# Attention scores: a node's value kept in SBUF by its run's place and spread to edges inside the pass, in place of a scatter and a setup stage

## The chip, the cores and the metric

One NeuronCore of one Trainium2 chip runs one program, launched once. The metric is the device time of that program in microseconds (us), the median of three runs.

## The reference

Four layers of a graph network over 12,500 nodes of 128 features and 200,000 edges, sorted by destination. Each layer gathers per edge, sums per destination node and ends with a residual and a layer norm. The change is in the fourth, a graph attention with 4 heads of 32:

```python
q = (x @ Wq).reshape(n, H, D); k = (x @ Wk).reshape(n, H, D); v = (x @ Wv).reshape(n, H, D)
scores = einsum('ehd,hd->eh', q[src], a_q) + einsum('ehd,hd->eh', k[dst], a_k)
scores = where(scores >= 0, scores, 0.2 * scores)
scores = scores + sum(q[src] * edge_embed_table[edge_type], axis=-1)
m = maximum(segment_max(scores, dst), -100)
ex = exp(scores - m[dst]); alpha = ex / (segment_sum(ex, dst)[dst] + 1e-10)
out = segment_sum(alpha * v[src], dst) @ Wout + bout
```

The second term of `scores` depends on the destination alone: four numbers per node, one per head. They are called kd here.

## The kernel before

Edges are held as 1,568 tiles (`NT`) of 128 (`TE`). Within a tile, edges of one destination are neighbours and form a run; `rank_T` gives each edge its run's number in the tile. Nodes are held as 98 columns of 128, taken in 14 windows (`NWIN`) of 7 columns (`WB`).

**The stages, in order.** Setup (edge lists, ranks, a search of each node's first edge; `keys` and `starts_d` are written to DRAM). `node_table("L0 messages")`, a pass and sums for layer 0, `node_layer("L0")`; `message_pass`, `node_layer("L1")`; `edge_pass("E2")`, `node_table("L2a")`; `edge_pass("E3")`, `node_layer("L2b")`; `attention_setup`, `attention_pass`, `attention_border`, `node_layer("L3")`. Each stage is one or more blocks; a block ends when all engines have ended. Within a block each engine has its own queue, written out by hand, with semaphores between them.

**`node_table("L0 messages")`.** SP loads 14 windows of x (L742), then waits for group numbers, reads them into registers (L846) and clears 100 row groups of `by_source` (L850). ScalarE's queue clears `kd_edge` in DRAM, 3.3 MB, at the stage's start (L923).

**`node_layer("L2b")`.** POOL gathers 98 columns of sums by indirect DMA (L1069). Per window k, VectorE adds and scales (`update`, two windows ahead), ScalarE applies relu (L1163), VectorE adds x and takes statistics (L1246 to L1251), copies window k-1's products to the table (L1272 to L1274) and forms the scale (L1257, L1258); ScalarE writes the normed rows (L1172), TensorE turns them (L1118), ScalarE copies them out (L1177), TensorE multiplies by Wv and the score weights (L1125, L1127). kd is kept in `kd_node`. After its gathers POOL scatters kd to each node's first edge in `kd_edge` (98 indirect DMAs, L1076).

**`attention_setup`.** Three blocks: kd rows, marks and edge types are loaded; POOL gathers the first kd of each row of tiles (13 indirect DMAs, L2138) while `kd_edge` is read back (L2152); VectorE holds each value over its run with a scan, TensorE turns it, VectorE copies it to `kd_T` and makes three masks `kind_T` from the edge types (13 rounds).

**`attention_pass`.** 98 halves of 16 tiles. In each, POOL gathers 16 tiles of table rows (L2235) into one of three buffers; VectorE's index copy for the buffer's next use comes after its last read of it (L2287, L2293). VectorE forms the scores (L2262 to L2271), TensorE turns them (L2306), VectorE scans for run maxima (L2277 to L2281), ScalarE takes exp, TensorE turns back (L2312, L2313), ScalarE and VectorE form the messages, TensorE sums them per run (L2322), ScalarE empties PSUM (L2341) and SP stores. SP:

```python
sp.wait_ge(c["z_ready"].sem, c["z_ready"].at(2 * i + s + 1))
load(i + 1, s)
sp.wait_ge(evacuated[0].sem, evacuated[0].at(8 * (2 * i + s + 1)))
sp.dma_start(runs3_view[:, halves(i, s), :], sums[:, s, :, :]).then_inc(stored[s].sem, 16)
```

The source pass of layer 0 already reads 8 run places of `tile_place` into SP registers (L1478) for 8 DMAs (L1481).

Of the kernel before, what the change touches and what calls it, by code (L numbers as in the profile page):

```python
# [5 lines left out]
ALU = mybir.AluOpType  # L6
# [80 lines left out]
def build(nc, a, out, ctx):  # L87
# [32 lines left out]
    kd_edge = dram("kd_edge", [NCH * TE * TE + NPAD, H])  # L120
    kd_rows = dram("kd_rows", [NPAD, H])
# [5 lines left out]
    kd_node = sb("kd_node", [NP, NW, H])  # L127
# [10 lines left out]
    first_edge = sb("first_edge", [NP, NW])  # L138
    place = sb("place", [NP, NW], I32)
    tile_place = sb("tile_place", [1, NT + 2 * HB], I32)  # L140
    spot = sb("spot", [NP, NW], I32)
# [189 lines left out]
    with nc.Block() as block:  # L331
# [43 lines left out]
        def _(sp):  # L375
# [3 lines left out]
            setup_dma.close(32)  # L379
# [134 lines left out]
    tile_total = sb("tile_total", [NP, NW], at=work)  # L514
    tmp_n = sb("tmp_n", [NP, NW], at=work)
    spare = sb("spare_rows", [NP, NW], at=work)
# [10 lines left out]
    with nc.Block() as block:  # L527
        @block.gpsimd
        def _(pool):
# [4 lines left out]
            nc.gpsimd.iota(spare[:, :], pattern=[[NP, NW]], base=NCH * TE * TE, channel_multiplier=1,  # L534
                           allow_small_or_imprecise_dtypes=True)
# [29 lines left out]
        def _(dve):  # L565
# [67 lines left out]
            with dve.Fori(0, NPAIR - 1) as i:  # L633
# [31 lines left out]
                                                 ALU.add, ALU.add))  # L665
            ch.link(nc.vector.scalar_tensor_tensor(tmp_n[:, :], tmp_n[:, :], -PAD_PLACE, in_tile[:, :], ALU.add, ALU.add))
# [5 lines left out]
            ch.link(nc.vector.reciprocal(dinv[:, :], tmp_n[:, :]))  # L672
            ch.link(nc.vector.tensor_tensor(tile_f[:, :], first_edge[:, :], spare[:, :], ALU.subtract))
            ch.link(nc.vector.tensor_tensor(tile_f[:, :], tile_f[:, :], present[:, :], ALU.mult))
            ch.link(nc.vector.tensor_tensor(tile_f[:, :], tile_f[:, :], spare[:, :], ALU.add))
            nc.vector.tensor_copy(spot[:, :], tile_f[:, :])
# [93 lines left out]
    def node_table(kind, x_in, tab_in, tab_out):  # L770
# [12 lines left out]
        NID = -(-NGROUP // 128)  # L783
        if messages:
# [43 lines left out]
        with nc.Block() as block:  # L828
            @block.vector
            def _(dve):  # L830
                if messages:

                    nc.vector.memset(rows_in[:, NW - 1, :], 0.0).then_inc(c["dve_setup"].sem, 1)

        with nc.Block() as block:
            @block.sync
            def _(sp):
                if messages:
                    sp.wait_ge(c["dve_setup"].sem, c["dve_setup"].at(1))
                for k in range(NWIN):  # L840
                    load_nodes(sp, rows_in[:, columns(k), :], source, k, nodes_in[k].sem)
                if messages:
# [35 lines left out]
            def _(pe):  # L878
# [34 lines left out]
                for k in range(NWIN):  # L913
                    if k + 1 < NWIN:
                        turn(k + 1)
                    product(k)

            @block.scalar
            def _(act):
                if messages:  # L920

                    rest = NCH * TE * H // TE
# [70 lines left out]
    def node_layer(kind, x_in, x_out, tab_in, tab_out, sums_in=None):  # L993
# [28 lines left out]
        def agg_of(k):  # L1022
            return agg[:, columns(k), :]
# [1566 lines left out]
```

## Time and profile before

| | |
|---|---|
| median of three runs | 12303.88 us (12298.0 to 12304.43) |
| the profiled execution | 12299.52 us, span 12297.8 us |
| TensorE, VectorE busy | 6434.9 us (52%), 5113.8 us (42%) |
| ScalarE, POOL busy | 3021.6 us (25%), 8422.7 us (68%) |
| DMA | 1474.86 MB, mean 120 GB/s |

Times in a profile row are us from the span's start, then us of duration; "x4" merges four instructions. What stands in brackets is the idle time before and what ended it. "L12 <- X: a, b, c" means that line 12 waited for X, a us in total, b times, c us at the longest. A row of stretches gives its length, then the busy us (instructions) of TensorE, its weight loads, VectorE, ScalarE and POOL, the granted TensorE clock (1 is full speed), the DMA share and GB/s.

### The profile page before, as it was taken

The numbers are of one execution on the slowest core, as the hardware profiler recorded it, in microseconds if no ns is written. First come the engines' busy times: TensorE is split into PE (matmuls) and PEld (weight loads), VectorE is DVE, ScalarE is ACT, GpSimd is POOL, SyncE is SP. The second block draws the span as 40 slices with busy tenths as digits, with TensorE's granted clock in tenths as the row PEclk, the third lists the DMA queues.
The fourth block names the chain that finished last, engine by engine and source line by source line (L and its number), as shares of the span: only waits on it lengthen the run. The fifth ranks groups of instructions, "written<-read, shape, count | busy, mean of one in ns | idle before, by whom it ended". The sixth has DMA issues, their size and how long they took to land. (4 is left out here: it accounts for less than half of the span.)

```text
span 12297.8 us, 148773 instructions
## 1 busy us (share of the span) xinstructions
PE 6434.9 (52%) x33894; PEld 4891.3 (40%) x33894; DVE 5113.8 (42%) x16719; ACT 3021.6 (25%) x5509; POOL 8422.7 (68%) x9102
## 2 busy tenths in 40 slices
PE   1366666678699999953333333333333423333333
PEld 1243334378555555543333333333333313333332
DVE  6355556554466665642222222222222423334345
ACT  4122222211555444531111110111111202222223
POOL 3677777744177777757777776777777657777773
PEclk6688888899899999965555555555555556666665
DMA  5733333366344444443333333333333433333333
GB/s 189 169 105 104 104 104 104 104 219 228 98 136 131 133 135 131 136 120 104 106 103 103 107 103 111 103 104 106 103 103 107 137 64 115 115 119 115 116 118 82
DMA packets 1153415, 1474.86 MB, mean 120 GB/s; under 512 B 408363, under 2 KB 893905, under 8 KB 1103136
## 3 DMA queue, kind: packets, MB, share of 16 engines
q1 hardware_dynamic: 871696, 894.29, 23.1%
q0 software_dynamic: 274944, 575.97, 16.2%
q10 hardware_dynamic: 6672, 3.41, 0.1%
q8 instruction: 42, 0.69, 0.0%
q14 instruction: 61, 0.50, 0.0%
HBM read 818.37 MB, written 654.59 MB: 120 GB/s over the span
## 5 line engine op out<-in xcount | busy, mean ns | idle before, releaser
L1345 POOL DMA_INDIRECT E_got<-table,E_idx x3136 | 2982.4, 951 | 1022.4 <-issue 955.1
L1380 PE MATMUL ps<-E_got,E_onehot 128*128 128x128 f32 x6272 | 1462.2, 427 | 2503.2 <-DMA E_got<-table,E_idx 2503.2
L1380 PEld LDWEIGHTS ps<-E_got,E_onehot 128*128 128x128 f32 x6272 | 1356.8, 328 | 2608.6 <-issue 2608.6
L1896 POOL DMA_INDIRECT m_got<-table,idx x1568 | 1481.1, 945 | 710.1 <-issue 474.2
L1612 POOL DMA_INDIRECT by_source<-to_send,pos_i x1568 | 1526.6, 974 | 489.1 <-issue 452.1
L2235 POOL DMA_INDIRECT a_got<-table,a_idx x1568 | 1482.7, 946 | 534.1 <-issue 477.6
L1402 ACT ACTIVATE E_sums<-ps 128x512 f32<-128x512 f32 x784 | 468.0, 597 | 3505.6 <-PE ps L1380 3505.6
L1356 DVE COPY E_idx<-src_T 128x8 int32 (+1 forms) x392 | 76.4, 195 | 3010.1 <-PE ps L1380 3002.8
L2322 PE MATMUL ps<-a_msg,a_onehot 128*128 128x136 f32 x3136 | 628.7, 377 | 353.5 <-DVE a_msg L2287 299.9
L2322 PEld LDWEIGHTS ps<-a_msg,a_onehot 128*128 128x128 f32 x3136 | 578.5, 274 | 401.3 <-issue 323.6
L1361 DVE TENSOR_SCALAR E_onehot<-iota_run,E_rank 128x127 f32<-128x127 f32 x3136 | 669.5, 302 | 14.2
L2008 DVE TENSOR_TENSOR m_got<-m_got,ps 128x512 f32<-128x512 f32 x392 | 269.5, 688 | 713.8 <-DMA m_got<-table,idx 540.4
L1548 PE MATMUL ps<-of_bucket,up_to 128*128 128x400 bf16 x392 | 160.5, 409 | 775.5 <-DVE of_bucket L1500 690.3
L1551 PE MATMUL ps<-carry,pick_last 128*128 128x400 f32 x784 | 546.6, 796 | 0.0
L1723 PE MATMUL ps<-g_rows,g_onehot 128*128 128x130 f32 x3968 | 472.4, 278 | 95.0 <-ACT g_part L1686 62.5
L1723 PEld LDWEIGHTS ps<-g_rows,g_onehot 128*128 128x128 f32 x3968 | 454.0, 192 | 113.4 <-issue 113.3
L1908 PE MATMUL ps<-m_got,m_onehot 128*128 128x128 f32 x3136 | 454.9, 288 | 72.8 <-ACT m_got L1966 63.4
L1516 DVE TENSOR_TENSOR s_picked<-ps,of_bucket 128x400 f32<-128x400 f32 x392 | 225.2, 574 | 631.8 <-ACT carry L1583 423.4
L2341 ACT ACTIVATE a_sums<-ps 128x272 f32<-128x272 f32 x784 | 311.3, 397 | 670.9 <-PE ps L2322 652.9
L1567 PE MATMUL ps<-rows_in,turned_hot 128*128 128x128 f32 x3136 | 396.6, 280 | 106.9 <-ACT turned_hot L1587 104.9
L1706 POOL TENSOR_TENSOR sums_in<-sums_in,g_part 128x130 f32 x496 | 217.0, 438 | 343.6 <-issue 228.1
L1908 PEld LDWEIGHTS ps<-m_got,m_onehot 128*128 128x128 f32 x3136 | 381.0, 192 | 173.8 <-issue 171.8
(430 smaller groups left out, 12387.7 us busy)
## 6 DMA issues: line engine op xcount, KB each, us to landing
runs<-E_sums SPq DMA_DIRECT2D x196, 1024.0 KB
g_rows<-by_source SPq DMA_DIRECT2D x124, 1056.0 KB
runs<-a_sums SPq DMA_DIRECT2D x98, 1088.0 KB
rows_in<-by_run SPq DMA_DIRECT2D x1568, 64.0 KB
runs<-m_sums SPq DMA_DIRECT2D x98, 1024.0 KB
E_got<-table,E_idx POOLq DMA_INDIRECT x3136
ea<-edge_attr SPq DMA_DIRECT2D x97, 512.0 KB
by_source<-valid SPq DMA_DIRECT2D x1, 27456.0 KB
```

The lines of the kernel that those rows point to most:

```text
L1345: nc.gpsimd.indirect_dma_start(got[:, v, t, :], None, tab_in, bass.IndirectOffsetOnAxis(ap=idx4[:, v, t:t + 1], axis=0)).then_inc(gathered ...
L1361: ins = nc.vector.tensor_scalar(onehot[:, v, t, 0:TE - 1], iota_run[:, 0:TE - 1], rank4[:, v, t:t + 1], None, ALU.is_equal)
L1380: ins = nc.tensor.matmul(bank(2 * v + t // 4)[:, (t % 4) * F:(t % 4 + 1) * F], onehot[:, v, t, :], got[:, v, t, :], start=True, stop=True)
L1402: nc.scalar.activation(sums[:, s, first:first + 4, :].rearrange("p t f -> p (t f)"), bank(2 * v + q), ACT.Copy).then_inc(evacuated[0].sem, 1)
L1551: nc.tensor.matmul(cum(q), pick_last[:, :], carry[:, :].unsqueeze(1).to_broadcast([TE, 4, BUCKETS]), start=False, stop=True).then_inc(cum_ ...
L1567: ins = nc.tensor.matmul(bank(4 + q)[:, t * F:(t + 1) * F], turned_hot[:, q, t, :], rows_in[:, v, 4 * q + t, :], start=True, stop=True)
L1612: nc.gpsimd.indirect_dma_start(by_source, bass.IndirectOffsetOnAxis(ap=pos_i[:, v, t:t + 1], axis=0), to_send[:, v, t, :], None).then_inc( ...
L1723: ins = nc.tensor.matmul(out_of(v % 2, g), onehot[:, v, g, k, :], rows_in[:, v, g, k * AW:k * AW + SUM_W], start=k == 0, stop=k == GTS - 1)
L1896: nc.gpsimd.indirect_dma_start(got[:, v, t, :], None, tab_in, bass.IndirectOffsetOnAxis(ap=idx4[:, v, t:t + 1], axis=0)).then_inc(gathered ...
L1908: ins = nc.tensor.matmul(bank(5 + r % 2)[:, t * F:(t + 1) * F], onehot[:, r, t, :], got[:, r // 2, (r % 2) * GT + t, :], start=True, stop= ...
L2235: nc.gpsimd.indirect_dma_start(got[:, g, t, :], None, table3, bass.IndirectOffsetOnAxis(ap=idx3[:, g, t:t + 1], axis=0)).then_inc(gathered ...
L2322: ins = nc.tensor.matmul(bank(4 + q % 4)[:, (t % 2) * RW:(t % 2 + 1) * RW], onehot[:, s, t, :], msg[:, s, t, :], start=True, stop=True)
```

## The change

kd no longer goes through DRAM. In `node_layer("L2b")` VectorE makes the one-hot and splits each window's kd in three bf16 parts (a copy, three casts and two subtractions of 128x28); seven TensorE products with a one-hot of each node's number among the nodes that have edges (`in_run`) put them in order of run, and ScalarE copies them to `kd_place` in SBUF at places read into its registers (`keep_places`). The table's V part is copied by ScalarE instead of VectorE. In each half of the pass TensorE reads 16 run places into registers, picks 128 kd values per tile (16 products), ScalarE copies them, and 16 more products with `run_hot` spread them to edges. `run_hot` is made by VectorE from the tile's ranks, which SP loads from a new DRAM array, copied to all partitions. The scatter, the clearing of `kd_edge` and `attention_setup` are dropped; edge types are turned in `node_table("L2a")`. `x` is kept in a ring of 4 windows in L2b, and residuals are formed in place.

```diff
 # setup, SP: one more array to DRAM
+            sp.dma_start(ranks_d.rearrange("(c p) k -> p c k", p=128), ranks[:, :, :]).then_inc(setup_dma.sem, 16)
 # node_table("L0 messages"), ScalarE queue
-                    act.dma_start(kd_edge[0:NCH * TE * TE, :].rearrange("(p a e) h -> p a (e h)", p=128, a=rest),
-                                  zeros[:, 0:TE].unsqueeze(1).to_broadcast([128, rest, TE])).then_inc(window_in[0].sem, 16)
 # node_table("L2a"), TensorE after its last product; VectorE casts the types in window 12 and copies the banks at the end
+                    for k in range(NCH):
+                        ins = nc.tensor.transpose(bank(k // 4)[:, (k % 4) * TE:(k % 4 + 1) * TE], type_f[:, k, :], ident[:, :])
 # node_layer("L2b"), POOL
-                        for w in range(NW):
-                            if w % WB == 0:
-                                pool.wait_ge(c["table_out"].sem, c["table_out"].at(w // WB + 1))
-                            nc.gpsimd.indirect_dma_start(kd_edge, bass.IndirectOffsetOnAxis(ap=spot[:, w:w + 1], axis=0),
-                                                         kd_node[:, w, :], None).then_inc(gathered[2].sem, 16)
 # TensorE, after table(k), for window k-1
+                def by_place(k):
+                    pe.wait_ge(kd_ready.sem, kd_ready.at(k + 1))
+                    if k:
+                        pe.wait_ge(kd_kept.sem, kd_kept.at(WB * k))
+                    for j in range(WB):
+                        ins = nc.tensor.matmul(ps[0:3 * H, j * TE:(j + 1) * TE], kd_parts[:, k % 2, j, :, :].rearrange(
+                            "p k h -> p (k h)"), of_place[:, k % 2, j, :], start=True, stop=True)
+                    ins.then_inc(kd_placed.sem, 1)
 # ScalarE (before its first window it also clears kd_place, 12 x 12672)
+                def keep_places(k):
+                    act.wait_ge(kd_placed.sem, kd_placed.at(k + 1))
+                    _, at = nc.values_load_multi_w_load_instructions(first_place[0:1, k, :], engines=(mybir.EngineType.Activation,),
+                                                                     min_val=0, max_val=N)
+                    for j in range(WB):
+                        nc.scalar.activation(kd_place[:, bass.ds(at[j], TE)], ps[0:3 * H, j * TE:(j + 1) * TE], ACT.Copy
+                                             ).then_inc(kd_kept.sem, 1)
+                        act.wait_ge(kd_kept.sem, kd_kept.at(WB * k + j + 1))
 # ScalarE, in each window after turned[:, 2] is copied out
+                        act.wait_ge(c["table_product"].sem, c["table_product"].at(k + 1))
+                        act.wait_ge(tab_stored[k % 2].sem, tab_stored[k % 2].at(16 * (k // 2)))
+                        nc.scalar.activation(tab[:, k % 2, :, 0:F], pV, ACT.Copy).then_inc(c["z_ready"].sem, 1)
+                        if k:
+                            keep_places(k - 1)
 # VectorE, table(k)
-                        nc.vector.tensor_copy(tk[:, :, 0:F], pV)
-                        nc.vector.tensor_copy(kd_node[:, columns(k), :], pS[:, :, (1 + KINDS) * H:(2 + KINDS) * H])
+                        nc.vector.tensor_tensor(of_place[:, s, :, :], numbers.unsqueeze(1).to_broadcast([NP, WB, TE]),
+                                                in_run[:, columns(k)].unsqueeze(2).to_broadcast([NP, WB, TE]), ALU.is_equal)
+...
 # attention_pass, VectorE, after top_start of half n
+                def turned_ranks(n, s, lap):
+                    dve.wait_ge(ranks_loaded[s].sem, ranks_loaded[s].at(16 * (lap + 1)))
+                    dve.sem_inc(pause.sem, 1)
+                    nc.vector.tensor_scalar(run_hot[:, :, :].rearrange("p t e -> p (t e)"), ranks_in[:, s, :], which[:, 0:1], None,
+                                            ALU.is_equal).then_inc(hot_ready.sem, 1)
 # VectorE, before the scores
+                    dve.wait_ge(edge_kd_ready.sem, edge_kd_ready.at(n + 1))
+                    ch.link(nc.vector.tensor_reduce(kd[:, :, :], edge_kd.rearrange("p (t k h) -> p h t k", k=3, h=H), AX.X, ALU.add))
 # TensorE, for half n+1, between the transposes L2313 and the sums L2322 of half n
+                def kd_of_edges(n):
+                    _, places = nc.values_load_multi_w_load_instructions(
+                        tile_place[0:1, bass.ds(n * HB, HB)], engines=(mybir.EngineType.PE,), min_val=0, max_val=N)
+                    for t, at in enumerate(places):
+                        ins = nc.tensor.matmul(run_kd[:, t * 3 * H:(t + 1) * 3 * H], kd_place[:, bass.ds(at, TE)], pick_part[:, :],
+                                               start=True, stop=True)
+                    ins.then_inc(run_kd_ready.sem, 1)
+                    pe.wait_ge(hot_ready.sem, hot_ready.at(n + 1))
+                    pe.wait_ge(run_kd_out.sem, run_kd_out.at(n + 1))
+                    pe.sem_inc(pause.sem, 1)
+                    for t in range(HB):
+                        ins = nc.tensor.matmul(edge_kd[:, t * 3 * H:(t + 1) * 3 * H], run_hot[:, t, :],
+                                               kd_run[:, t * 3 * H:(t + 1) * 3 * H], start=True, stop=True)
+                    ins.then_inc(edge_kd_ready.sem, 1)
 # SP, per half
+                        sp.wait_ge(hot_ready.sem, hot_ready.at(2 * i + s + 1))
+                        load_ranks(i + 1, s)
```

## Rows read from the trace of the kernel before

**Rows 1.** The attention pass: its stretch, then groups (busy us, mean ns, idle before)

```profile
10040.00:12003.00 1963.00, 704.02 (x3395) 613.19 (x3395) 773.32 (x1558) 397.03 (x986) 1482.68 (x1568) 0.65 0.37 116
...
L2235 POOL DMA_INDIRECT a_got<-table,a_idx x1568 | 1482.7, 946 | 534.1 <-issue 477.6 <-DVE a_idx L2245 56.5
```

**Rows 2.** Timeline of one half of the pass, TensorE and VectorE

```profile
10082.59 0.60 DVE L2262 TENSOR_TENSOR picked<-a_got,kind_T 128x64 f32<-128x64 f32 x3 [9.37 <-DMA a_got<-table,a_idx]
...
10084.43 0.40 PE L2306 MATMUL ps<-ident,score 128*64 128x128 f32 x1 [8.22 <-DVE score L2271]
...
10086.76 0.31 PE L2313 MATMUL ps<-ident,top_start 64*128 64x64 f32 x1
...
10090.20 3.73 PE L2322 MATMUL ps<-a_msg,a_onehot 128*128 128x136 f32 x16 [3.12 <-DVE a_msg L2287]
...
10094.41 2.12 PE L2322 MATMUL ps<-a_msg,a_onehot 128*128 128x136 f32 x16 [0.49 <-ACT a_sums L2341]
```

**Rows 3.** Timeline of one window of L2b, ScalarE and VectorE

```profile
9732.38 2.80 ACT L1172 ACTIVATE L2b_nx<-L2b_res,L2b_drift,L2b_std 128x128 f32<-128x128 f32 x7 [3.57 <-DVE L2b_drift L1258]
...
9737.02 0.92 ACT L1177 ACTIVATE L2b_turned<-ps 128x896 f32<-128x896 f32 x1 [1.85 <-PE ps L1118]
9737.84 0.94 ACT L1163 ACTIVATE L2b_res<-L2b_res 128x896 f32<-128x896 f32 x1
...
9738.81 1.09 DVE L1246 TENSOR_TENSOR L2b_res<-L2b_res,L2b_xb 128x896 f32<-128x896 f32 x1 [1.87 <-ACT L2b_res L1163]
...
9741.42 0.58 DVE L1251 BATCH_NORM_AGGREGATE L2b_mv<-L2b_stats 128x2 f32<-128x6 f32 x7
...
9744.19 1.09 DVE L1272 COPY L2b_tab<-ps 128x896 f32<-128x896 f32 x1 [2.19 <-PE ps L1127]
...
9745.48 0.19 DVE L1257 RECIPROCAL L2b_std<-L2b_std 128x7 f32<-128x7 f32 x1
...
9745.90 0.49 ACT L1172 ACTIVATE L2b_nx<-L2b_res,L2b_drift,L2b_std 128x128 f32<-128x128 f32 x1 [3.57 <-DVE L2b_drift L1258]
```

**Rows 4.** Timeline from L2b's last table copy to the pass's first gather

```profile
9880.55 0.27 DVE L1274 COPY L2b_tab<-ps 128x112 f32<-128x112 f32 x1
...
9918.33 0.96 POOL L1076 DMA_INDIRECT kd_edge<-kd_node,spot  x1 [0.30 <-issue]
...
9930.15 0.17 DVE L2109 MEMSET type_i<- 128x128 int32 x1 [49.33 <-PEq L1035]
...
10041.00 0.94 POOL L2235 DMA_INDIRECT a_got<-table,a_idx  x1 [56.55 <-DVE a_idx L2245]
```

**Rows 5.** Two source lines: registers read on SP, and its DMAs (ns min/median/max; first, last start)

```profile
L1478 SPq TENSOR_LOAD <-tile_place x196: 520/524/673, 488.3 to 2454.5; - x196
...
L1481 SPq DMA_DIRECT2D rows_in<-by_run x1568: 332/333/1256, 491.1 to 2460.8; - x196
```

**Rows 6.** Small operations on ScalarE and TensorE: a group, then a timeline line

```profile
L1583 ACT ACTIVATE carry<-ps 128x100 f32<-128x100 f32 x392 | 99.3, 253 | 1391.0 <-PE ps L1551 1391.0
...
1502.32 0.61 PE L1558 MATMUL ps<-ident_b,s_onehot 128*128 128x128 bf16 x8
```

**Rows 7.** Timeline where VectorE's long one-input operations meet an indirect DMA of POOL

```profile
9967.22 1.03 DVE L2145 CAST type_f<-type_i 128x1664 f32<-128x1664 int32 x1 [34.29 <-PEq L2106]
9967.86 1.60 POOL L2138 DMA_INDIRECT first_kd<-kd_rows,first_i  x1 [48.57 <-PEq L2134]
9968.28 1.05 DVE L2146 TENSOR_SCALAR keep<-keep 128x1716 f32<-128x1716 f32 x1
9969.76 0.96 POOL L2138 DMA_INDIRECT first_kd<-kd_rows,first_i  x1 [0.31 <-issue]
```

**Rows 8.** One source line: window loads issued by SP in two stages

```profile
L742 SPq DMA_DIRECT2D L2a_in<-table x14: 396/1742/2108, 7501.1 to 7521.6; - x14
...
L742 SPq DMA_DIRECT2D L0m_in<-x x13: 403/2461/3064, 291.5 to 315.9; - x13
```

**Rows 9.** SP's waits, first 700 us: the write of the setup's arrays

```profile
SPq L331 <- DMA starts_d<-marks: 8.5, 1, 8.5
```

More of the change, by code:

```diff
@@ L119, in build @@
     by_source = dram("by_source", [NGROUP * GROUP, AW])
-    kd_edge = dram("kd_edge", [NCH * TE * TE + NPAD, H])
-    kd_rows = dram("kd_rows", [NPAD, H])
+    ranks_d = dram("ranks_d", [NCH * TE, TE])
     ident = sb("ident", [128, 128])
@@ L1025, in res_of @@
         def res_of(k):
-            return res[:, k % RING, :, :] if has_agg else sums_in[:, columns(k), 0:F]
+            return agg[:, columns(k), 0:F] if in_place else res[:, k % RING, :, :]
         with nc.Block() as block:
@@ L1030, in _ @@
             def _(dve):
+                if kind == "L2b":
+                    nc.vector.tensor_copy(numbers, iota_run[:, :])
                 if not whole(x_in, NWIN - 1):
@@ L1042, in _ @@
                     sp.wait_ge(c["dve_setup"].sem, c["dve_setup"].at(1))
-                for k in range(NWIN):
-                    load_nodes(sp, xb[:, columns(k), :], x_in, k, nodes_in[k].sem)
+                for k in range(XR):
+                    load_nodes(sp, x_of(k), x_in, k, nodes_in[k].sem)
                     if k < 2 and has_own:
@@ L1136, in _ @@
                         table(k)
+                    if kind == "L2b" and k:
+                        by_place(k - 1)
+                if kind == "L2b":
+                    by_place(NWIN - 1)
             @block.scalar
@@ L1183, in update @@
                     ch = Chain(dve, update_chain, per_update, k)
-                    now, xk = res_of(k), xb[:, columns(k), :]
+                    now, xk = res_of(k), x_of(k)
                     if k >= RING:
@@ L1308, in node_layer @@
             c[k].close(n)
+        if kind == "L2b":
+            dve_chain.close(5 * n)
+            c["z_ready"].close(n)
+            c["z_out"].close(n)
         update_chain.close(per_update * n)
@@ L2226, in drive, with _ @@
                 half(6 * TRIPS + u, u, 2 * TRIPS, 3 * TRIPS)
+        with nc.Block() as block:
+            @block.gpsimd
+            def _(pool):
+                nc.gpsimd.iota(which[:, :], pattern=[[0, 1]], base=0, channel_multiplier=1, allow_small_or_imprecise_dtypes=True)
+            @block.vector
+            def _(dve):
+                nc.vector.tensor_copy(pick_part[:, :], ident[0:3 * H, 0:3 * H])
+                nc.vector.tensor_copy(numbers, iota_run[:, 0:TE - 1])
         with nc.Block() as block:
@@ L2349, in load, with load_ranks @@
                         sp.dma_start(mark[h * HB:(h + 1) * HB, s, :], starts_d[halves(i, s), :]).then_inc(loaded[s].sem, 16)
-                load(0, 0)
-                load(0, 1)
+                def load_ranks(i, s):
+                    sp.dma_start(ranks_in[:, s, :], ranks_d[halves(i, s), :].rearrange("t e -> (t e)").partition_broadcast(TE)
+                                 ).then_inc(ranks_loaded[s].sem, 16)
+                for s in range(2):
+                    load_ranks(0, s)
+                    load(0, s)
                 with sp.Fori(0, NPASS - 1) as i:
@@ L2374, in attention_pass @@
         evacuated[0].close(16 * NPASS)
-        c["dve_setup"].close(1)
+        for s in range(2):
+            ranks_loaded[s].close(16 * (NPASS + 1 - s))
+        for k in (hot_ready, run_kd_ready, run_kd_out, edge_kd_ready):
+            k.close(2 * NPASS + 1)
         for k in ("ea_out", "ea_turned", "hid_ready", "hid_out", "ef_ready", "ef_out", "z_ready", "msg_out"):
```

236 lines of the change are left out of this document (110 added, 126 removed).

## The prediction

> **What bounds the kernel now.** I read the page's table of 40 slices first: the last sixth, the attention pass, looks alike in all its slices, so its rate is a steady one. The stretch of the pass [rows 1] shows no engine full except POOL: 1482.7 us busy and 477.6 us of issue gaps between its gathers, 1960.3 of 1963 us. That is 1.25 us for each of 1,568 indirect DMAs, 20.0 us for a half of 16. The reader is to see that POOL waits for nobody in there (56.5 us is one wait, for the stage to begin), so that the pass is as long as POOL makes it, and all else is hidden until it needs over 20.0 us per half or holds POOL up. The timeline of one half [rows 2] then tells what room TensorE has, the timeline of a window [rows 3] what sets the pace of L2b (a ring VectorE, ScalarE, TensorE, VectorE; POOL is ahead of it), and the timeline between the stages [rows 4] what the scatter and the setup cost: L2b's last table copy ends at 9880.8, POOL scatters on until 9919.3, the setup starts at 9930.15 and the pass's first gather at 10041.00. So 160 us lie between L2b's last table copy and the pass, and in these stand the scatter and the setup that the change drops.
>
> **The sum** is made against the profiled execution, 12299.5 us (1.7 us of it outside the span); the median of before is 4.4 us above it.
>
> **L2b grows.** Now a window takes 13.52 us, from 9732.38 to 9745.90 [rows 3]. In the new order ScalarE, after it has copied out the turned rows, waits for the table product, copies V, keeps the places of the window before, and only then runs the relu for which VectorE waits. What was parallel becomes one chain:
> - L1172's start to L1177's start, 4.64; from there to the end of the table product (L1272's start), 7.17;
> - V's copy on ScalarE, as L1177, also 896 columns from PSUM: 0.92, with hand-over 0.95;
> - `keep_places`: 5.5, see below;
> - relu to VectorE's start at L1246, 0.97; from there to the end of L1251, 3.19;
> - VectorE's `table`: a one-hot of 896, as L1246 also 896, 1.09; copy of kd, three casts, two subtractions and the table copy, each about 0.2 (L1257 0.19, L1274 0.27) and with hand-overs: 2.65 in all;
> - L1257's start to the next L1172, 0.42.
>
> That is 25.5 us, 12.0 more. For `keep_places` the trace has no ScalarE case. SP reads 8 registers and checks them: from the load's start at 488.3 to its first DMA at 491.1, 2.8 us, 0.52 of it the load [rows 5]; 7 registers make 2.5. Seven copies of 128 columns, each waiting for the one before: L1583 takes 0.253 for 100 [rows 6], so 0.28 and about 0.15 of hand-over each, 3.0. Together 5.5; bounded below by the load and seven bare copies (2.3), above by 2.8 and 0.6 a copy (7.0). The first window has no `keep_places` (+6.5), twelve more have (+144): L1172 of the last window starts 150 us later. Behind it were 13.2 us to the end of L1274; now come 11.8 to the product, 0.95, two `keep_places` and 0.65 for seven products: 24.4, 11 more. L2b's last work ends at 9880.8 + 150 + 11 = 10042. One small block and the index copies, 2.7 by estimate, put the first gather at 10044.9 instead of 10041.0: **+4 us** for L2b, scatter and setup together (between -41 and +25 by the bounds of `keep_places`, which counts 14 times). The 160 us between the stages are spent inside L2b. Clearing `kd_place` (12,672 columns on ScalarE) lies before its first relu, while the first gathers run. The x loads in a ring of 4 and the stores behind which they stand on SP have two windows of 25 us to land.
>
> **The pass: POOL is held up once per half.** `turned_ranks` is a VectorE operation of 2,048 elements with one SBUF input, from SBUF to SBUF. The only place where such long ones meet an indirect DMA is in the old setup [rows 7]: the gather at 9967.86 took 1.60 us instead of 0.94 and ended at 9969.46, 0.13 after VectorE's L2146; the next, with VectorE idle, took 0.96. 1716 elements took 1.05 us, so 2,048 take 1.25: as long as POOL's whole cycle of 1.25, so that it always meets a gather. The hold-up is bounded below by nothing (if this form doesn't touch POOL), then by the 0.66 of the row, and above by the whole 1.25; the gap of 0.30 between gathers takes some in, which leaves 0.95. I take 0.8, between 0.66 and 0.95: 98 halves, **+78 us** (0 to 122). POOL has no slack to give it back from.
>
> The Trainium skill ("SBUF — State Buffer", section "Who interferes with whom") says the same as a rule: a copy, cast or tensor_scalar in a mode that uses both ports shuts POOL out until it ends, and descriptor generation with it. It speaks against this change, and the 0.13 us agree with the "~115 ns" given there. By the full block of that rule the term would be near 1.25 x 98 = 122, by the row 65.
>
> **The pass: TensorE, hidden.** Register reads for 16 places: load 0.9, the rest of rows 5 doubled 4.6, together 5.5. 16 products with a register offset: L1558 needs 0.076 each [rows 6], with the offset 0.11: 1.8. ScalarE's copy of 192 columns 0.4, 16 more products 1.2: 8.9. From rows 2, a half needs 2.64 (10084.43 to 10087.07) and 6.33 (10090.20 to 10096.53) besides; 17.9 in all, under 20.8. TensorE idles 3.1 us where the new work stands, so it ends 5.8 us later in each half; this matters only in the last one: with VectorE's reduction of kd, **+6 us** (3 to 10). VectorE was busy 7.9 us per half and gets 1.7 more, ScalarE 4.1 and gets 0.4: no bound. SP loads 1 MB per half (8 KB to each of 128 partitions), 50 GB/s beside 116 at a DMA share of 0.37; it is issued a half ahead of its use, and gathers have two buffers of slack. No wait of SP is new in effect: `hot_ready` for half n was raised in half n-1.
>
> **Elsewhere.** The clearing of `kd_edge` ran beside SP's 14 window loads of layer 0: they start every 2.03 us (24.4 over 12) instead of 1.58 (20.5 over 13) in L2a [rows 8], and SP's register reads and clears stand behind them: **-7 us** (0 to -10, by the medians). `ranks_d` adds 0.85 MB to 2.6 MB for whose landing SP waited 8.5 us at a block's end [rows 9]: **+3** (0 to 4). L2a's 13 transposes and 4 bank copies lie beside the last table store and its landing and stick out a little: **+1.5** (0 to 6). The few setup operations on VectorE and the spare rows cancel: 0.
>
> Sum: 78 + 4 + 6 - 7 + 3 + 1.5 = 85.5, so 12385 for a profiled execution and **12389 us** as a median.
>
> **The rivals.**
> - *The likeliest, 0.64*: as summed, 12340 to 12450 by its own bounds.
> - *POOL isn't held up, 0.16*: the compare with a per-partition number may run in a form that leaves POOL's port alone, or POOL's writes slip in between. For it: only one gather in the rows was held up, and two long operations stood back to back. Against it: the ends fit to 0.13 us. Then 12389 - 78 = 12311, within the noise. It decides against my sign: from a hold-up under 0.18 us per half on, the change is no longer slower.
> - *The same, and `keep_places` near its lower bound, 0.08*: 12311 - 45 = 12266, faster. The removed 160 us would then show as a gain of 38.
> - *TensorE becomes the bound, 0.08*: register reads on its queue dearer than on SP, or products with register offsets that drain the array. It decides from 11.8 us for the new steps on (20.8 less 8.97); at 14 us a half takes 23.0 and the pass grows by 294 instead of 78: 12605.
> - The rest, 0.04: gathers that land late behind the rank copies.
>
> **The numbers.** 0.2% (25 us) is about what a measurement of this kernel can tell from no change. Faster 0.10 (the third case and a part of the second), same 0.16, slower 0.74. The range 12290 to 12455 holds the likeliest case and most of the second; the two outer cases are left out.
>
> **What would show it.** One gather of L2235 per half longer by about 0.8 us: its mean near 0.99 us instead of 946 ns, with VectorE's rank compare ending 0.1 us before the long ones; a half of 20.8 us. Windows of L2b at 25 us, ScalarE's copies to `kd_place` in front of every relu. First gather of the pass 10030 to 10070. SP's layer-0 loads at 1.6 us. The prediction is wrong if POOL's mean stays at 946 ns, if a window of L2b takes under 22 us, or if POOL waits for index copies inside the pass.

## The result and the profile after

The changed kernel takes 12372.53 us in the median (12368.57 to 12374.2), the kernel before 12303.2 on the same chip: a ratio of 1.0056, 95% interval 1.0044 to 1.0068. The profiled execution has a span of 12371.6 us, 73.8 more than before. The forecast was 12389 in a range of 12290 to 12455.

Four stretches share out the 73.8 us; what parts them are starts of POOL gathers that both kernels have:

| stretch | before, us | after, us | difference |
|---|---|---|---|
| start to L2b's first gather | 9660.5 | 9662.0 | +1.5 |
| from there to the pass's first gather | 380.5 | 373.7 | -6.8 |
| the pass, first to last gather | 1959.3 | 2033.1 | +73.8 |
| from there to the end | 297.5 | 302.8 | +5.3 |

The pass: its stretch, then groups of the page, against [rows 1]. L2236 is the gather, L2247 the rank compare, L2317 the products that pick a tile's kd.

```profile
10035.00:12070.00 2035.00, 896.89 (x6526) 785.35 (x6527) 912.03 (x1751) 429.54 (x1082) 1556.46 (x1568) 0.66 0.50 162
...
L2236 POOL DMA_INDIRECT a_got<-table,a_idx x1568 | 1556.5, 993 | 479.1 <-issue 477.6
...
L2317 PE MATMUL ps<-pick_part,kd_place 12*128 12x12 bf16 x1584 | 194.8, 185 | 559.5 <-issue 559.3
...
L2247 DVE TENSOR_SCALAR run_hot<-ranks_in,which 128x2048 bf16<-128x2048 f32 x99 | 127.4, 1286 | 37.0 <-DVE top_start L2291 32.1 <-DMA ranks_in<-ranks_d 4.5 <-issue 0.4
```

POOL is busy 1556.5 us instead of 1482.7, and its gaps are the same 477.6. Only 1.5 us of its idle time is a wait for an index copy, and that stands at the very start. So all of the pass's growth, 73.8 us, is time inside gathers. The timeline says which gathers:

```profile
10061.25 0.94 POOL L2236 DMA_INDIRECT a_got<-table,a_idx  x1 [0.30 <-issue]
10062.25 1.29 DVE L2247 TENSOR_SCALAR run_hot<-ranks_in,which 128x2048 bf16<-128x2048 f32 x1 [0.35 <-DVE top_start L2291]
10062.50 1.85 POOL L2236 DMA_INDIRECT a_got<-table,a_idx  x1 [0.30 <-issue]
10064.65 0.94 POOL L2236 DMA_INDIRECT a_got<-table,a_idx  x1 [0.30 <-issue]
...
11016.95 1.29 DVE L2247 TENSOR_SCALAR run_hot<-ranks_in,which 128x2048 bf16<-128x2048 f32 x1 [0.26 <-DVE top_start L2291]
11017.40 1.66 POOL L2236 DMA_INDIRECT a_got<-table,a_idx  x1 [0.30 <-issue]
```

One gather per half, the one that starts under the compare, is long; its neighbours take 0.94. The compare ends at 10063.54 and the gather at 10064.35, 0.81 later; the other pair ends at 11018.24 and 11019.06, 0.82 apart. So it is in 96 of the 98 long gathers of this trace: they start 0.18 to 0.54 us after the compare does and end 0.81 to 0.83 us after it ends, wherever they started. The two others had started 0.13 and 0.32 us before it and end 0.12 us after it, like the gather of [rows 7], which had started before the second operation there.

TensorE's new steps for the next half, and the sums behind them, against [rows 2]:

```profile
10062.37 0.31 PE L2342 MATMUL ps<-ident,top_start 64*128 64x64 f32 x1
...
10068.26 1.95 PE L2317 MATMUL ps<-pick_part,kd_place 12*128 12x12 bf16 x16 [5.58 <-issue]
10070.34 0.33 ACT L2362 ACTIVATE kd_run<-ps 128x192 bf16<-128x192 f32 x1 [7.22 <-PE ps L2317]
10070.82 0.57 PE L2324 MATMUL ps<-kd_run,run_hot 128*128 128x12 bf16 x16 [0.60 <-ACT kd_run L2362]
10071.25 3.97 PE L2352 MATMUL ps<-a_msg,a_onehot 128*128 128x136 f32 x16
```

The 5.58 us in brackets, put down to "issue", are where the 16 register reads stand. The sums start 8.6 us after the last transpose, where there were 3.1 before.

One window of L2b, against [rows 3]: ScalarE (ACT) and VectorE (DVE).

```profile
9785.18 2.80 ACT L1225 ACTIVATE L2b_nx<-L2b_agg,L2b_drift,L2b_std 128x128 f32<-128x128 f32 x7 [2.69 <-DVE L2b_drift L1319]
...
9789.82 0.92 ACT L1230 ACTIVATE L2b_turned<-ps 128x896 f32<-128x896 f32 x1 [1.84 <-PE ps L1145]
...
9796.99 0.92 ACT L1234 ACTIVATE L2b_tab<-ps 128x896 f32<-128x896 f32 x1 [6.25 <-PE ps L1154]
9800.29 2.55 ACT L1203 ACTIVATE kd_place<-ps 12x128 f32 x7 [2.38 <-issue]
9802.88 0.95 ACT L1216 ACTIVATE L2b_agg<-L2b_agg 128x896 f32<-128x896 f32 x1
9803.86 1.09 DVE L1307 TENSOR_TENSOR L2b_agg<-L2b_agg,L2b_xb 128x896 f32<-128x896 f32 x1 [14.12 <-ACT L2b_agg L1216]
...
9806.96 1.06 DVE L1337 TENSOR_TENSOR of_place<-ps,in_run 128x896 bf16<-128x896 f32 x1
...
9809.12 0.27 DVE L1345 COPY L2b_tab<-ps 128x112 f32<-128x112 f32 x1
...
9810.07 2.03 ACT L1225 ACTIVATE L2b_nx<-L2b_agg,L2b_drift,L2b_std 128x128 f32<-128x128 f32 x5 [2.69 <-DVE L2b_drift L1319]
```

The window takes 24.9 us instead of 13.52. In it the reads of seven places (2.38) and the seven copies (2.55) stand between V's copy (9796.99) and the relu (9802.88), and VectorE waits 14.12 us for that relu.

From L2b's last copy to the pass, against [rows 4]:

```profile
10031.01 2.55 ACT L1203 ACTIVATE kd_place<-ps 12x128 f32 x7 [3.60 <-issue]
...
10035.67 0.96 POOL L2236 DMA_INDIRECT a_got<-table,a_idx  x1 [1.52 <-DVE a_idx L2251]
```

The 160 us between L2b and the pass are gone: 2.1 are left behind L2b's last copy, now one to `kd_place`. But L2b itself, from its first gather to its last copy, takes 371.5 us instead of 220.3.

Layer 0's window loads, against [rows 8], and SP's wait for the written arrays, against [rows 9]:

```profile
L739 SPq DMA_DIRECT2D L0m_in<-x x13: 402/1512/1755, 293.1 to 309.2; - x13
```

```profile
SPq L329 <- DMA ranks_d<-ranks: 6.0, 1, 6.0
```

The loads start every 1.34 us now (16.1 over 12) instead of 2.03, and begin 1.6 us later. SP waits 6.0 us for three arrays where it waited 8.5 for two.

### The profile page after: what moved, and what is told of

Its sections match the earlier page's. It is cut to its first block and busy times, and to the rows that moved or that the text cites. A ratio compares the mean times of both kernels' runs of the same rounds, so it can differ in the third digit from the quotient of the medians.

```text
span 12371.6 us, 161693 instructions
## 1 busy us (share of the span) xinstructions
PE 6627.9 (54%) x37108; PEld 5080.5 (41%) x37109; DVE 5218.9 (42%) x16883; ACT 3105.2 (25%) x5721; POOL 8385.9 (68%) x8992
## 3 DMA queue, kind: packets, MB, share of 16 engines
q1 hardware_dynamic: 870032, 994.46, 24.9%
## 5 line engine op out<-in xcount | busy, mean ns | idle before, releaser
L2236 POOL DMA_INDIRECT a_got<-table,a_idx x1568 | 1556.5, 993 | 479.1 <-issue 477.6
L2352 PE MATMUL ps<-a_msg,a_onehot 128*128 128x136 f32 x3136 | 600.9, 365 | 47.7 <-ACT a_sums L2379 47.7
L1805 PE MATMUL ps<-g_rows,g_onehot 128*128 128x130 f32 x3968 | 472.3, 278 | 91.5 <-ACT g_part L1768 62.6
L2317 PE MATMUL ps<-pick_part,kd_place 12*128 12x12 bf16 x1584 | 194.8, 185 | 559.5 <-issue 559.3
L2270 DVE SCALAR_TENSOR_TENSOR picked<-kind_T,a_got 128x64 f32<-128x64 f32 (+1 forms) x294 | 60.2, 260 | 952.6 <-DMA a_got<-table,a_idx 952.6
L1630 PEld LDWEIGHTS ps<-of_bucket,up_to 128*128 128x128 bf16 x392 | 39.3, 100 | 1025.4 <-issue 1025.4
```

What stands on the lines that cost most here:

```text
L1805: ins = nc.tensor.matmul(out_of(v % 2, g), onehot[:, v, g, k, :], rows_in[:, v, g, k * AW:k * AW + SUM_W], start=k == 0, stop=k == GTS - 1)
L2236: nc.gpsimd.indirect_dma_start(got[:, g, t, :], None, table3, bass.IndirectOffsetOnAxis(ap=idx3[:, g, t:t + 1], axis=0)).then_inc(gathered ...
L2352: ins = nc.tensor.matmul(bank(4 + q % 4)[:, (t % 2) * RW:(t % 2 + 1) * RW], onehot[:, s, t, :], msg[:, s, t, :], start=True, stop=True)
```

## The experiments

All are timed beside the kernel before on the same chip; chips differ by some 10 us, so ratios are compared. "Pass" is from its first to its last gather, "L2b" from its first gather to the pass's first, both in the profiled execution.

| kernel | median, us | before there | ratio (95% interval) | gather mean, ns | pass, us | L2b, us |
|---|---|---|---|---|---|---|
| before | 12303.2 | | | 946 | 1959.3 | 380.5 |
| the change | 12372.53 | 12303.2 | 1.0056 (1.0044 to 1.0068) | 993 | 2033.1 | 373.7 |
| hot_from_psum | 12300.48 | 12313.7 | 0.9988 (0.9979 to 0.9998) | 946 | 1960.2 | 373.8 |
| hot_in_16 | 12309.49 | 12313.7 | 0.9997 (0.9987 to 1.0007) | 954 | 1973.4 | 374.0 |
| hot_in_4 | 12311.25 | 12306.31 | 1.0005 (0.9995 to 1.0014) | 955 | 1973.5 | 373.5 |
| hot_in_2 | 12319.5 | 12306.31 | 1.0011 (1.0001 to 1.0020) | 960 | 1982.5 | 373.3 |
| compare_twice | 12445.47 | 12313.7 | 1.0106 (1.0090 to 1.0123) | 1034 | 2097.6 | 376.1 |
| before_long_compare | 12379.49 | 12313.7 | 1.0051 (1.0035 to 1.0068) | 986 | 2021.9 | 385.5 |
| keep_after_relu | 12314.05 | 12316.0 | 0.9999 (0.9990 to 1.0009) | 993 | 2033.6 | 312.0 |
| l2b_reordered | 12249.17 | 12316.0 | 0.9945 (0.9929 to 0.9962) | 994 | 2034.6 | 245.8 |
| both_psum | 12170.37 | 12316.0 | 0.9881 (0.9865 to 0.9898) | 944 | 1956.6 | 245.9 |
| clear_back | 12385.45 | 12316.0 | 1.0058 (1.0041 to 1.0074) | 993 | 2033.3 | 373.4 |

### What holds POOL up

**hot_from_psum** keeps the rank copies, the register reads and the one-hot, and changes the form of the compare. `which_ps` holds the partition numbers in PSUM, where VectorE copies them once, in a block ahead of the pass (left out here).

```diff
-                    nc.vector.tensor_scalar(run_hot[:, :, :].rearrange("p t e -> p (t e)"), ranks_in[:, s, :], which[:, 0:1], None,
-                                            ALU.is_equal).then_inc(hot_ready.sem, 1)
+                    nc.vector.tensor_tensor(run_hot[:, :, :].rearrange("p t e -> p (t e)"), ranks_in[:, s, :],
+                                            which_ps.to_broadcast([TE, HB * TE]), ALU.is_equal).then_inc(hot_ready.sem, 1)
```

> The changed kernel with one edit: the rank compare is a tensor_tensor whose second input is the partition number in PSUM, in place of a tensor_scalar with that number from SBUF. It is longer on VectorE (I estimate 2.2 us, as the message product of 128x2048 with one operand in PSUM takes 2.28). Theory A, the form of the compare holds POOL up: the mean of POOL's gathers in the pass goes from 993 ns back to 946, the pass is 98 x 0.75 = 74 us shorter, time about 12299. Theory B, the 50 GB/s of rank copies or VectorE's load on SBUF make one gather per half longer, whatever form the compare has: mean stays near 993, time 12372 or more. Theory C, the gathers are fine again but the compare, 0.9 us longer in VectorE's chain, makes VectorE or TensorE late: POOL then waits for index copies; a half would have to pass 20.0 us for it, and VectorE is busy under 11 us of it, so I give that little.

```profile
11016.93 2.29 DVE L2253 TENSOR_TENSOR run_hot<-ranks_in,ps 128x2048 bf16<-128x2048 f32 x1 [0.36 <-DVE top_start L2297]
11017.32 0.95 POOL L2242 DMA_INDIRECT a_got<-table,a_idx  x1 [0.30 <-issue]
11018.57 0.94 POOL L2242 DMA_INDIRECT a_got<-table,a_idx  x1 [0.30 <-issue]
```

The compare is 1.0 us longer, and the gathers under it take 0.95 and 0.94. The pass is 72.9 us shorter, with the rank copies still there. Theory A holds; B, the rank copies, and C, VectorE late, fall.

The edit changes two things at once, the operation's name and the place of its second input. The kernel before shows which of them counts, in a tensor_tensor of L2b whose two inputs both lie in SBUF:

```profile
9732.35 1.09 DVE L1204 TENSOR_TENSOR L2b_res<-L2b_agg,L2b_own 128x896 f32<-128x896 f32 x1
9732.49 1.77 POOL L1069 DMA_INDIRECT L2b_agg<-runs,node_row  x1 [0.31 <-issue]
```

The gather ends 0.82 us after that operation too. In that trace 59 gathers are held in this way, by 0.06 to 0.85 us, under six source lines of tensor_tensors with both inputs in SBUF (L613, L956, L1200, L1204, L1215, L1246), and all end 0.81 to 0.83 us after the operation; none of the 365 that start under an operation of over 0.9 us with an input in PSUM is more than 0.06 us longer. So the place of the input frees POOL, not the name tensor_tensor.

**before_long_compare** adds the compare to the kernel before, and nothing else in the pass; the tile that it reads is filled once, in a block ahead of the pass.

```diff
                     dve.sem_inc(c["hid_out"].sem, 1)
+                    nc.vector.tensor_scalar(blank_hot[:, :], blank[:, :], ident[:, 0:1], None, ALU.is_equal)
```

> The kernel before with one compare more per half of the attention pass: tensor_scalar, is_equal, 128x2048 from SBUF to SBUF, at the place where the change has its own; its output is used by nothing. No rank copies, no register reads. Theory A: mean of the pass's gathers 946 to 993 ns, time 12303 + 74 = 12377. Theory B, the rank copies do it: time stays 12303. A result between them would share the 74 us out.

```profile
11009.25 0.94 POOL L2242 DMA_INDIRECT a_got<-table,a_idx  x1 [0.30 <-issue]
11009.74 1.50 DVE L2291 TENSOR_SCALAR blank_hot<-blank,ident 128x2048 bf16<-128x2048 f32 x1
11010.50 1.56 POOL L2242 DMA_INDIRECT a_got<-table,a_idx  x1 [0.30 <-issue]
```

The operation alone costs the old pass 62.6 us (1959.3 to 2021.9), 85% of the 73.8. The missing 11 us lie in where the compare falls in POOL's cycle, which the whole trace tells:

| the compare starts | times | the compare | the gather | more gather time, mean |
|---|---|---|---|---|
| 0.13 us before a gather's start | 7 | 1.29 us | ends 0.82 after it | 1.03 |
| from 0.04 before to 0.47 us after a gather's start | 36 | 1.29 us | this one ends 0.12 after it | 0.64 |
| 0.47 to 0.68 us after a gather's start | 45 | waits, 1.31 to 1.53 us | this one keeps its 0.94, the next ends 0.81 after it | 0.61 |
| later than 0.71 us after a gather's start | 9 | 1.29 us | the next ends 0.81 to 0.82 after it | 0.80 |

These gathers are 65 us longer in all than at 0.94 each. In the change the 96 that start under the compare cost 0.79 each and all long ones together 77 us. That covers the missing 11. VectorE waits at times, as in the lines shown (1.50 us), but the one that starts first does not always go first: in the table's second line 32 of the 36 gathers had started before the compare and were held all the same.

**compare_twice** adds the same line to the changed kernel, behind the index copy at the half's end.

```diff
                     nc.vector.tensor_copy(idx3[:, g, :], src_T[:, bass.ds((n + 3) * HB, HB)]
                                           ).then_inc(idx_ready[g].sem, 1)
+                    nc.vector.tensor_scalar(blank_hot[:, :], blank[:, :], ident[:, 0:1], None, ALU.is_equal)
```

> The changed kernel with a second compare of the same form and size per half, on a tile of its own, after the index copy at the half's end; its output is used by nothing. Theory A: a second hold-up per half of 0.75 us, gather mean 1.04 us, time 12372 + 74 = 12446. Theory B: 12372. If the hold-up depends on where in a gather the compare falls, the second one will give another price than 0.75, anything from 0 to 1.25 - then its lines in the timeline should show one gather per half with another length.

```profile
11005.77 1.73 POOL L2239 DMA_INDIRECT a_got<-table,a_idx  x1 [0.30 <-issue]
...
11009.05 1.56 POOL L2239 DMA_INDIRECT a_got<-table,a_idx  x1 [0.30 <-issue]
11009.13 0.17 DVE L2307 COPY a_idx<-src_T 128x16 int32 x1 [0.26 <-DVE a_msg L2301]
11009.22 1.28 DVE L2309 TENSOR_SCALAR blank_hot<-blank,ident 128x2048 bf16<-128x2048 f32 x1
```

The pass grows by another 64.5 us, 0.66 per half. The second gather had started 0.17 before its compare and ends at 11010.61, 0.11 after it, as in [rows 7]. In the trace 96 gathers stand so, started 0.12 to 0.18 us before this compare, and take 1.57 us on average, 0.62 more than alone. So two prices are seen: 0.62 us where the gather has just begun, and 0.63 to 0.98 (0.79 on average, in the change) where it starts under the compare.

**hot_in_2, hot_in_4, hot_in_16** cut the compare, in the same form.

```diff
-                    nc.vector.tensor_scalar(run_hot[:, :, :].rearrange("p t e -> p (t e)"), ranks_in[:, s, :], which[:, 0:1], None,
-                                            ALU.is_equal).then_inc(hot_ready.sem, 1)
+                    for t in range(0, HB, 8):      # 4 in hot_in_4, 1 in hot_in_16
+                        ins = nc.vector.tensor_scalar(run_hot[:, t:t + 8, :].rearrange("p t e -> p (t e)"),
+                                                      ranks_in[:, s, t * TE:(t + 8) * TE], which[:, 0:1], None, ALU.is_equal)
+                    ins.then_inc(hot_ready.sem, 1)
```

> The changed kernel with the rank compare cut in 16 tensor_scalars of 128x128, the same form and the same work. Theory A1, a short operation holds a gather up only where it meets its start, and the 0.30 us gaps take in most of it: the two source passes of layer 2 have 16 such compares of 302 ns per half and a gather mean of 951 ns, 5 ns over 946, so 0.08 us per half or 8 us in all; time about 12372 - 74 + 8 = 12306. Theory A2, the hold-up goes by the total time of such operations (16 x 0.25 to 0.3 = 4 to 5 us, three times the 1.28 now): mean up to 1.1 us, time up to 12520. Theory B, rank copies: 12372, no change.

> The changed kernel with the rank compare cut in two tensor_scalars of 128x1024. Theory H1, what counts is how long one operation lasts: a gather that starts under it waits for that operation's end alone (1.29 us for 2,048 elements and 3.29 for sixteen of 128 give about 0.68 for 1,024), so the hold-up per half falls to the half or less: gather mean 960 to 975 ns, time 12325 to 12350 where the changed kernel takes 12372. Theory H2, operations back to back hold on as one (as the two of the old setup held one gather for both): mean 993 ns or above, time 12372.

> The same cut in four tensor_scalars of 128x512, about 0.38 us each. H1: between the halves and the sixteenths, gather mean 950 to 962 ns, time 12307 to 12328. H2: mean 993 ns.

```profile
11015.83 1.42 DVE L2248 TENSOR_SCALAR run_hot<-ranks_in,which 128x1024 bf16<-128x1024 f32 x2 [0.37 <-DVE top_start L2293]
11016.23 1.18 POOL L2236 DMA_INDIRECT a_got<-table,a_idx  x1 [0.30 <-issue]
```

```profile
11026.33 3.25 DVE L2248 TENSOR_SCALAR run_hot<-ranks_in,which 128x128 bf16<-128x128 f32 x16 [0.37 <-DVE top_start L2293]
11026.76 0.95 POOL L2236 DMA_INDIRECT a_got<-table,a_idx  x1 [0.30 <-issue]
11028.01 1.01 POOL L2236 DMA_INDIRECT a_got<-table,a_idx  x1 [0.30 <-issue]
11029.34 1.05 POOL L2236 DMA_INDIRECT a_got<-table,a_idx  x1 [0.31 <-issue]
```

The first fence is of the kernel with two pieces, the second of that with sixteen. Against hot_from_psum's 1960.2 us the pass is longer by 22.3, 13.3 and 13.2 us for 2, 4 and 16 pieces, and by 72.9 for one. Sixteen pieces keep VectorE busy more than twice as long (3.25 us) and cost POOL a fifth. H1 and A1 hold: two pieces leave under a third of the hold-up, and the 95 gathers that start under the first piece end 0.81 to 0.83 us after that piece, not after the second. H2, that operations back to back hold on as one, and A2, that their total time counts, fall. The sizes were less well foreseen: sixteen pieces cost 13 us where 8 were expected, and the time with two lies below its range. The totals of the three are too close together to rank them.

### What L2b spends

**keep_after_relu**: on ScalarE the next window's relu goes ahead of `keep_places`.

```diff
                         nc.scalar.activation(tab[:, k % 2, :, 0:F], pV, ACT.Copy).then_inc(c["z_ready"].sem, 1)
+                        if k + 1 < NWIN:
+                            activate(k + 1)      # the relu, before at the top of the loop
                         if k:
                             keep_places(k - 1)
```

> The changed kernel with one edit in L2b: ScalarE runs the relu of the next window before it keeps the places of the last one, not behind them. Theory D, the window of 24.9 us is one chain in which the 5.0 us of keeping (2.5 of register reads, 2.55 of copies) stand: they now lie beside VectorE's 6.9 us of residual, statistics and table, so 12 windows shrink to 19.9 us, the pass begins 60 us earlier, and the time falls by 60, to 12312 on a chip where the changed kernel takes 12372 (0.995 of it). Theory E, a window is bound by something else (VectorE's table work of 3.7 us behind the product and its semaphores, or the x loads and stores that SP has in its queue): the windows stay at 24 to 25 us.

```profile
9799.17 2.80 ACT L1228 ACTIVATE L2b_nx<-L2b_agg,L2b_drift,L2b_std 128x128 f32<-128x128 f32 x7 [1.81 <-DVE L2b_drift L1324]
...
9811.80 0.94 ACT L1215 ACTIVATE L2b_agg<-L2b_agg 128x896 f32<-128x896 f32 x1
9812.78 1.09 DVE L1312 TENSOR_TENSOR L2b_agg<-L2b_agg,L2b_xb 128x896 f32<-128x896 f32 x1 [9.04 <-ACT L2b_agg L1215]
9814.57 2.55 ACT L1203 ACTIVATE kd_place<-ps 12x128 f32 x7 [1.83 <-issue]
...
9818.99 1.26 ACT L1228 ACTIVATE L2b_nx<-L2b_agg,L2b_drift,L2b_std 128x128 f32<-128x128 f32 x3 [1.53 <-DVE L2b_drift L1324]
```

A window takes 19.8 us (19.9 expected), L2b is 61.7 us shorter (60 expected).

**l2b_reordered** also places kd on TensorE ahead of `table(k)` and copies V last.

```diff
 # TensorE
+                    if kind == "L2b" and k:
+                        by_place(k - 1)
                     if has_table:
                         table(k)
-                    if kind == "L2b" and k:
-                        by_place(k - 1)
 # ScalarE
+                        if k + 1 < NWIN:
+                            activate(k + 1)
+                        if k:
+                            keep_places(k - 1)
                         act.wait_ge(c["table_product"].sem, c["table_product"].at(k + 1))
                         act.wait_ge(tab_stored[k % 2].sem, tab_stored[k % 2].at(16 * (k // 2)))
                         nc.scalar.activation(tab[:, k % 2, :, 0:F], pV, ACT.Copy).then_inc(c["z_ready"].sem, 1)
-                        if k:
-                            keep_places(k - 1)
```

> The changed kernel with L2b put in another order: TensorE places kd of the last window before it turns the next rows; ScalarE, once the turned rows are copied out, runs the next relu, then keeps the last window's places while TensorE multiplies, and copies V last. Theory D: only 4.64 (rows written and turned), 0.92 (copied out), about 6.2 until the product is there, 3.7 of VectorE's table work and 0.4 stay in the chain: a window of 15.9 us, 9 less in 13 windows, the pass begins 117 us earlier and the time is 12255 where the changed kernel takes 12372. The 160 us between L2b and the pass that the change saved would then show as a gain over the kernel before. Theory E: windows of 20 us or more, since ScalarE's work of a window (3.3 + 0.9 + 0.9 + 5.0 + 0.9 and its hand-overs) fills it, or loads are late.

```profile
9767.76 2.80 ACT L1228 ACTIVATE L2b_nx<-L2b_agg,L2b_drift,L2b_std 128x128 f32<-128x128 f32 x7 [1.99 <-DVE L2b_drift L1324]
9772.41 0.92 ACT L1233 ACTIVATE L2b_turned<-ps 128x896 f32<-128x896 f32 x1 [1.84 <-PE ps L1145]
9773.22 0.94 ACT L1215 ACTIVATE L2b_agg<-L2b_agg 128x896 f32<-128x896 f32 x1
9775.64 2.55 ACT L1203 ACTIVATE kd_place<-ps 12x128 f32 x7 [1.48 <-issue]
9779.62 0.92 ACT L1241 ACTIVATE L2b_tab<-ps 128x896 f32<-128x896 f32 x1 [1.43 <-PE ps L1154]
...
9782.72 0.49 ACT L1228 ACTIVATE L2b_nx<-L2b_agg,L2b_drift,L2b_std 128x128 f32<-128x128 f32 x1 [1.99 <-issue]
```

A window takes 15.0 us (15.9 expected) and L2b is 127.9 us shorter (117 expected). The keeping now ends at 9778.19, before the product that V's copy waits for, and is hidden. Theory D holds, E falls.

**both_psum** joins this order and the compare from PSUM.

> Both edits at once: L2b in that order, and the rank compare with the partition number in PSUM. If the two costs are independent, as theories A and D have it, they add: 74 + 117 = 191 less than the changed kernel, about 12181, and 122 less than the kernel before (ratio 0.990). A rival: L2b's ScalarE fills its window first (theory E) and only the 74 and some 60 are won: 12240.

```profile
L2247 POOL DMA_INDIRECT a_got<-table,a_idx x1568 | 1479.9, 944 | 479.5 <-issue 477.5
```

12170.37 us beside 12316.0: 146 us or 1.2% faster than the kernel before, and by the ratios (1.0056 less 0.9881, of 12310) some 215 us faster than the change. By the profiles the two savings add: the pass is 76.5 us shorter than the change's, L2b 127.8, together 204.

**clear_back** puts the clearing of 3.3 MB back at its old place, into an array that nothing reads.

```diff
+                if messages:
+                    act.dma_start(unread.rearrange("(p a e) h -> p a (e h)", p=128, a=rest),
+                                  zeros[:, 0:TE].unsqueeze(1).to_broadcast([128, rest, TE])).then_inc(window_in[0].sem, 16)
```

> The changed kernel with the clearing of 3.3 MB of DRAM put back at the start of layer 0's message table, into an array that nothing reads. Theory F: SP's 13 window loads there are issued every 2.03 us again instead of every 1.35 (16.1 us over 12), and the stage is about 8 us longer; the time rises by 7 at most, hard to tell in the total. Theory G: the loads were slower for another reason that the change took away (the spare rows and spots of the setup): they stay at 1.35 us.

```profile
L740 SPq DMA_DIRECT2D L0m_in<-x x13: 402/2352/3037, 293.0 to 317.8; - x13
```

The loads start every 2.07 us again: theory F holds for them, G falls. From SP's first load to POOL's first operation on the sums of the source pass (`sums_in`) it takes 196.8, 204.0 and 204.1 us in the three profiles with the clearing and 185.6 to 198.6 in the nine without; on the chip of clear_back it is 204.1 beside 195.2, 197.4 and 198.2. So this stretch is 6 to 9 us shorter without the clearing, as expected. In the total nothing can be told (1.0058 against 1.0056). In the profiles before and after, the 9.6 us won at the start of the source pass are 4.2 at the first gather of `message_pass`, 1.2 at that of `edge_pass("E2")`, and 1.5 us lost at that of L2b. Where they go was not tested.

## Why the prediction was right

The sign, the cause and the size were right; the median is 16.5 us below the forecast. Of these, 11.7 us lie in the terms below; the forecast also added 4.4 us from the profiled execution to the median, and the change's median is 0.8 us below its profiled execution. By its own terms:

| term | forecast | measured |
|---|---|---|
| POOL held up | +78 (0.8 a half) | +73.8 (0.75 a half) |
| L2b, scatter and setup | +4 | -6.8 |
| TensorE in the last half | +6 | +5.3 |
| clearing, rank array, L2a | -2.5 | +1.5, within the scatter of profiles |

**POOL.** The price lay between the two bounds that I had from one row: 0.66, and 0.95 for the whole cycle less the gap. The fit of 0.13 us was one of two cases, a gather caught after it had begun, and so the sign that I gave, the compare ending 0.1 us before the long gathers, did not come: nearly all end 0.81 to 0.83 us after it. The price follows from three lengths: 1.29 for the compare, less 0.37 (mean) from its start to the gather's start, less the 0.13 by which the 0.82 that is left of the gather then is short of its full 0.94. That gives 0.79 for one gather. The 0.75 a half is the growth of all gathers over the kernel before, where some were already a little longer than 0.94. The middle term depends on where the compare falls, which no row of before could tell; with other places the same operation cost from 0.43 to 1.04 us in before_long_compare. That 0.8 came so near is in part luck. The 0.82 itself stood in the trace of the kernel before, under tensor_tensors like L1204, and I had looked at operations with one input alone. Nor is the place in [rows 7] the only one where a long operation with one input meets an indirect DMA, as the prediction says: L574 in setup does too, and hardly holds it up (last section).

The Trainium skill ("SBUF — State Buffer", section "Who interferes with whom") has a tensor_scalar that uses both ports shut POOL out until it ends, and an operation with at most one input from SBUF, outside such modes, leave it alone. The trace agrees in kind: 0.81 to 0.83 us behind the compare for the gathers that start under it, and a mean of 946 ns with one input in PSUM. My term by that rule, 1.25 a half, is more than the 0.75 measured, for the reasons just given; and in compare_twice a gather that began 0.12 to 0.18 us before the compare does most of its 0.94 us of work under it, since only 0.12 is left when the compare ends.

**L2b.** Its chain was read right, and its window comes out at 24.9 us for 25.5. The term that was mis-sized is `keep_places`: 5.0 us from the end of V's copy to the relu, not 5.5 (2.4 of reads where I had 2.5, 2.55 of copies where I had 3.0). It counts 14 times, which is 7 of the 10.8 us by which this part came out lower. keep_after_relu and l2b_reordered show that the chain, and not the work, spent the 160 us: the same work in another order takes 245.8 us from L2b's first gather to the pass's, where the change takes 373.7.

**TensorE.** The 16 register reads took 5.58 us (5.5 forecast), 16 products 1.95 (1.8), ScalarE's copy 0.33 (0.4), the other 16 products 0.57 (1.2). From the last transpose to the sums are 8.6 us. The rival in which TensorE becomes the bound needed 11.8 us for the new steps; from the last transpose to the end of the last new product it is 8.7. With POOL freed, the half is back at 20.0 us with all these steps in it, so they are hidden there too.

**Elsewhere.** The gain in the loads is real and shown by clear_back (1.34 us a load, where I had 1.6); that it shortens the kernel is not shown. The rank array was put at +3 us, but SP's wait for the written arrays fell from 8.5 to 6.0 us while its first load came 1.6 us later. L2a's +1.5 is not seen: from its first load to the next pass's first gather it takes 148.7 us, 149.0 before.

The rival in which POOL isn't held up is excluded by hot_from_psum, compare_twice and before_long_compare together. Its forecast for what happens once the hold-up is gone was 7 us more than before; measured are 13 less (12300.48 beside 12313.7), and L2b, 10.8 us under its term, is the larger part of that miss.

## What to carry to other kernels

Where POOL's indirect DMAs are the bound, look at each long tensor_scalar from SBUF to SBUF, and each long tensor_tensor with both inputs in SBUF, that shares their time: here a tensor_scalar of 1.29 us cost 0.75 us of POOL, and a form with one operand in PSUM, 1.0 us longer on VectorE, cost it nothing. If the form can't be changed, cut the operation in two to four pieces (shown for the tensor_scalar). When a change moves work from a stage of its own into a loop, find where in the loop's chain it stands: the same new work made a window of L2b 11.4 us longer in one order and 1.4 in another, in which it lies where ScalarE waited anyway.

## What the runs showed of the hardware

- A gather that starts under a long compare ends 0.81 to 0.83 us after it, almost its full 0.94; one that began up to 0.47 us before the compare ends 0.12 us after it (in compare_twice and before_long_compare).
- A tensor_tensor of 1.1 to 1.3 us with both inputs in SBUF holds a gather that starts under it in the same way (59 in the kernel before, ends 0.81 to 0.83 us later). One that began up to 0.35 us before such an operation keeps its length (22 in the same trace, at most 3 ns longer).
- Not every long operation from SBUF holds POOL: in setup a tensor_scalar that also sums (L574, 128x1568, 1.85 us) left ten of the eleven gathers that started under it at their length and made one 0.10 us longer.
- Two compares of 128x1024 back to back cost POOL 22.3 us in 98 halves where one of 128x2048 cost 72.9: POOL gets in between two operations.
- VectorE waits where it starts 0.47 to 0.68 us into a gather: the compare then took 1.31 to 1.53 us, not 1.29.
- Reading a register from SBUF, with the checks behind it, cost 0.34 to 0.35 us on each of two engines: 5.58 for 16 on TensorE, 2.38 for 7 on ScalarE.
